# Combining expert rows and the third layer norm in one stage, four tiles at a time

## What was changed

The combine stage and the layer norm of the Mamba block become one stage, `combine_front_stage`. GpSimd issues the same 32 gathers. VectorE handles four tiles at a time: weighted additions and statistics of a tile as it arrives, aggregation of the four, and after the next four the normalization of the first four. TensorE transposes pairs of tiles over four banks instead of two, ScalarE takes four square roots instead of one and copies the columns. The clearing of semaphores keeps its place after `moe_stages`, which now ends with the expert stage, so it comes ahead of the gathers; `weight`, `gather_index` and `moe_out` are allocated by the caller.

```diff
--- before.py
+++ after.py
@@ -1118,13 +1118,29 @@
                             rest_rows(e + 1, s)
-def combine_stage(nc, x_sb, weight, gather_index, moe_out):
+def combine_front_stage(nc, x_sb, weight, gather_index, moe_out, ident, xT):
+    NQ4 = NT // 4
     with ExitStack() as ctx:
-        mem = Memory(nc, ctx, "comb")
+        mem = Memory(nc, ctx, "front2")
         part = mem.sb("part", [P, NT, TOPK, D])
+        stats, mv = mem.sb("stats", [P, NT, 6]), mem.sb("mv", [P, NT, 2])
+        rstd, std = mem.sb("rstd", [P, NT]), mem.sb("std", [P, NT])
+        xn = mem.sb("xn", [P, NT, D])
+        bank = [mem.ps(f"bank{i}", [P, BANK]) for i in range(4)]
         gathered = [mem.sem(f"gathered{i}") for i in range(NT)]
         added = mem.sem("added")
+        stats_done, aggr_done, var_done, sqrt_done, rstd_done, rows_ready, transposed, copied, split = (mem.sem(n) for n in (
+            "stats_done", "aggr_done", "var_done", "sqrt_done", "rstd_done", "rows_ready", "transposed", "copied", "split"))
+        def columns(t, part):
+            return part[:, :, 2 * t * P:(2 * t + 2) * P].rearrange("p k (j c) -> p j k c", j=2)
+        def banked(t):
+            return bank[t % 4][:, :].rearrange("p (j k c) -> p j k c", j=2, k=DK)
         with nc.Block() as block:
             @block.gpsimd
             def _(pool):
@@ -1137,29 +1153,84 @@
             @block.vector
             def _(dve):
-                for i in range(NT):
-                    dve.wait_ge(gathered[i], TOPK * 16)
-                    for k in range(TOPK):
-                        nc.vector.scalar_tensor_tensor(x_sb[:, i, :], part[:, i, k, :], weight[:, i, k:k + 1], x_sb[:, i, :],
-                                                       ALU.mult, ALU.add).then_inc(added, 1)
-                        dve.wait_ge(added, i * TOPK + k + 1)
-def moe_stages(nc, x_sb, ident, ap):
+                v = nc.vector
+                def statistics(q):
+                    for i in range(4 * q, 4 * q + 4):
+                        dve.wait_ge(gathered[i], TOPK * 16)
+                        for k in range(TOPK):
+                            v.scalar_tensor_tensor(x_sb[:, i, :], part[:, i, k, :], weight[:, i, k:k + 1], x_sb[:, i, :],
+                                                   ALU.mult, ALU.add).then_inc(added, 1)
+                            dve.wait_ge(added, i * TOPK + k + 1)
+                        v.bn_stats(stats[:, i, :], x_sb[:, i, :]).then_inc(stats_done, 1)
+                    for i in range(4 * q, 4 * q + 4):
+                        dve.wait_ge(stats_done, i + 1)
+                        v.bn_aggr(mv[:, i, :], stats[:, i, :]).then_inc(aggr_done, 1)
+                    dve.wait_ge(aggr_done, 4 * q + 4)
+                    v.tensor_scalar(rstd[:, 4 * q:4 * q + 4], mv[:, 4 * q:4 * q + 4, 1], LN_EPS, None, ALU.add).then_inc(var_done, 1)
+                def normalize(q):
+                    dve.wait_ge(sqrt_done, q + 1)
+                    v.reciprocal(rstd[:, 4 * q:4 * q + 4], std[:, 4 * q:4 * q + 4]).then_inc(rstd_done, 1)
+                    dve.wait_ge(rstd_done, q + 1)
+                    for i in range(4 * q, 4 * q + 4):
+                        v.tensor_scalar(xn[:, i, :], x_sb[:, i, :], mv[:, i, 0:1], rstd[:, i:i + 1],
+                                        ALU.subtract, ALU.mult).then_inc(rows_ready, 1)
+                def rest(t):
+                    dve.wait_ge(copied, t + 1)
+                    v.tensor_tensor(columns(t, xT[1]), banked(t), columns(t, xT[0]), ALU.subtract).then_inc(split, 1)
+                statistics(0)
+                for q in range(NQ4):
+                    if q + 1 < NQ4:
+                        statistics(q + 1)
+                    normalize(q)
+                    if q:
+                        rest(2 * q - 2)
+                        rest(2 * q - 1)
+                rest(2 * NQ4 - 2)
+                rest(2 * NQ4 - 1)
+            @block.tensor
+            def _(pe):
+                for t in range(NT // 2):
+                    pe.wait_ge(rows_ready, 2 * t + 2)
+                    if t >= 4:
+                        pe.wait_ge(split, t - 3)
+                    for j in range(2):
+                        for k in range(DK):
+                            last = nc.tensor.transpose(bank[t % 4][:, (j * DK + k) * P:(j * DK + k + 1) * P],
+                                                       xn[:, 2 * t + j, k * P:(k + 1) * P], ident[:, :])
+                    last.then_inc(transposed, 1)
+            @block.scalar
+            def _(act):
+                def root(q):
+                    act.wait_ge(var_done, q + 1)
+                    nc.scalar.activation(std[:, 4 * q:4 * q + 4], rstd[:, 4 * q:4 * q + 4], ACT.Sqrt).then_inc(sqrt_done, 1)
+                def copy(t):
+                    act.wait_ge(transposed, t + 1)
+                    nc.scalar.activation(columns(t, xT[0]), banked(t), ACT.Copy).then_inc(copied, 1)
+                root(0)
+                for q in range(NQ4):
+                    if q + 1 < NQ4:
+                        root(q + 1)
+                    copy(2 * q)
+                    copy(2 * q + 1)
+def moe_stages(nc, x_sb, ident, weight, gather_index, moe_out, ap):
     moe_in = nc.dram_tensor("moe_in", (NE * CAP + TOPK * T, D), F32, kind="Internal").ap()
-    moe_out = nc.dram_tensor("moe_out", (NE * CAP, D), F32, kind="Internal").ap()
-    with ExitStack() as ctx:
-        mem = Memory(nc, ctx, "moe")
-        weight = mem.sb("weight", [P, NT, TOPK])
-        gather_index = mem.sb("gather_index", [P, NT, TOPK], I32)
-        with ExitStack() as inner:
-            own = Memory(nc, inner, "moe_in")
-            xn = own.sb("xn", [P, NT, D])
-            xT = own.sb("xT", [P, DK, T])
-            layernorm_stage(nc, "ln1", x_sb, xn, xT, ident)
-            dispatch_stage(nc, xn, xT, weight, gather_index, ap["gating"], moe_in, ap["moe_consts"], ap["moe_spare"])
-        expert_stage(nc, ident, moe_in, moe_out, ap["moe_w1"], ap["moe_b1"], ap["moe_w2"], ap["moe_b2"])
-        combine_stage(nc, x_sb, weight, gather_index, moe_out)
+    with ExitStack() as inner:
+        own = Memory(nc, inner, "moe_in")
+        xn = own.sb("xn", [P, NT, D])
+        xT = own.sb("xT", [P, DK, T])
+        layernorm_stage(nc, "ln1", x_sb, xn, xT, ident)
+        dispatch_stage(nc, xn, xT, weight, gather_index, ap["gating"], moe_in, ap["moe_consts"], ap["moe_spare"])
+    expert_stage(nc, ident, moe_in, moe_out, ap["moe_w1"], ap["moe_b1"], ap["moe_w2"], ap["moe_b2"])
 def moe_layout(v):
@@ -2103,7 +2174,7 @@
                                            ALU.mult, ALU.add).then_inc(added, 1)
-def mamba_stages(nc, x_sb, ident, ap):
+def mamba_stages(nc, x_sb, ident, weight, gather_index, moe_out, ap):
     x_keep = nc.dram_tensor("x_keep", (T, D), F32, kind="Internal").ap()
     sums_d = nc.dram_tensor("sums_rows", (SG, NT, GH, P), F32, kind="Internal").ap()
     eac_d = nc.dram_tensor("decay_rows", (SG, NT, GC, 2, P), F32, kind="Internal").ap()
@@ -2114,9 +2185,7 @@
         cT, bnat, gm = mem.sb("cT", [P, T]), mem.sb("bnat", [P, NT, P]), mem.sb("gm", [P, NT, P])
         conv = mem.sb("conv", [P, XC + 2, CK + 1])
         acc = mem.sb("acc", [P, NT, P])
-        with ExitStack() as third:
-            xn = Memory(nc, third, "mamba_ln").sb("xn", [P, NT, D])
-            layernorm_stage(nc, "ln2", x_sb, xn, xT[0], ident, xT[1])
+        combine_front_stage(nc, x_sb, weight, gather_index, moe_out, ident, xT)
         with ExitStack() as inner:
             packed = Memory(nc, inner, "mamba_in").sb("packed", [P, T])
             mamba_front_stage(nc, x_sb, x_keep, xT, packed, (sums_d, eac_d, tabs_d), cT, bnat, gm, conv, ap, ident)
@@ -2707,9 +2776,12 @@
                          (mask[:, :], ap["edge"]), (wo[:, :, :], ap["wo"][0]))
             attention_front_stage(nc, ap["x"], x_sb, ap["ident"], ident, xT, constants)
             attention_stage(nc, x_sb, xT, ident, (w_in, wv_in, wo, rope, mask), ap["wqk"], ap["wo"], values_d)
-        moe_stages(nc, x_sb, ident, ap)
+        weight = mem.sb("weight", [P, NT, TOPK])
+        gather_index = mem.sb("gather_index", [P, NT, TOPK], I32)
+        moe_out = nc.dram_tensor("moe_out", (NE * CAP, D), F32, kind="Internal").ap()
+        moe_stages(nc, x_sb, ident, weight, gather_index, moe_out, ap)
         clear_semaphores(nc)
-        mamba_stages(nc, x_sb, ident, ap)
+        mamba_stages(nc, x_sb, ident, weight, gather_index, moe_out, ap)
         clear_semaphores(nc)
         softmoe_stages(nc, x_sb, ident, ap)
         store_stage(nc, x_sb, ap["out"])
```

## What the kernel has to compute

```python
x = x + attention(layernorm(x))
x = x + moe(layernorm(x))              # ends with: out[t] += w_eff * out_e[expert, place], two experts for each token
x = x + mamba(layernorm(x), ...)       # layernorm: (x - mean) / sqrt(var + eps) over the 256 columns
x = x + soft_moe(layernorm(x), ...)
```

## Baseline

| what | value |
|---|---|
| median of 3 runs | 3274.86 us (3269.99 to 3281.89) |
| the profiled execution: its time, its span | 3278.96 us, 3277.2 us |
| PE / VectorE (DVE) / ScalarE (ACT) / GpSimd (POOL) busy | 2771.2 / 2198.1 / 1649.6 / 1357.0 us |
| combine stage, first gather to last addition | 1494.6 to 1537.3 us of the span |
| mean granted TensorE clock over the span | 0.93 |

### Its profile

How to read it: one execution, slowest core, us unless ns; L and a number is a source line. 1 busy time by engine, 2 the same in 40 slices (tenths; PEclk the granted TensorE clock), 3 DMA queues, 4 the chain that set the end, 5 groups by cost and what they waited for, 6 DMA issues and landing times. The chain is left out here.

```text
span 3277.2 us, 49982 instructions
## 1 busy us (share of the span) xinstructions
PE 2771.2 (85%) x16112; PEld 2198.5 (67%) x16112; DVE 2198.1 (67%) x3777; ACT 1649.6 (50%) x3284; POOL 1357.0 (41%) x1263
## 2 busy tenths in 40 slices
PE   6988998999989719992469999999999982889798
PEld 5666766666667518992358888888888871556598
DVE  5666556556675426674669999999999958333354
ACT  4444434444343304440348777777787851344443
POOL 3655556556464230003026666666666652000100
PEclk9999999999999859996679999999999995899899
DMA  4000000000000033221223333333333321223222
GB/s 146 1 7 7 15 8 1 23 7 1 13 1 1 26 136 113 89 94 59 73 90 104 119 111 108 117 104 117 118 100 121 99 84 40 65 65 88 79 104 89
DMA packets 168558, 224.70 MB, mean 69 GB/s; under 512 B 12384, under 2 KB 137312, under 8 KB 163424
## 3 DMA queue, kind: packets, MB, share of 16 engines
q1 hardware_dynamic: 165216, 213.02, 19.7%
q0 software_dynamic: 3072, 8.39, 0.8%
HBM read 178.38 MB, written 42.99 MB: 68 GB/s over the span
## 5 line engine op out<-in xcount | busy, mean ns | idle before, releaser
L759 POOL TENSOR_TENSOR attn_probs<-attn_probs,attn_rinv 128x1024 f32<-128x1024 f32 (+6 forms) x256 | 355.8, 1397 | 311.4 <-DVE attn_rinv L609 302.2
L687 ACT ACTIVATE attn_probs<-attn_score,attn_nmax 128x1024 f32<-128x1024 f32 (+6 forms) x256 | 213.7, 835 | 239.8 <-DVE attn_nmax L604 233.4
L502 PE MATMUL attn_score<-attn_kT,attn_qT 128*128 128x512 f32 (+3 forms) x1248 | 309.5, 377 | 16.8 <-ACT attn_probs L687 14.2
L483 PE MATMUL attn_bank<-attn_pT,attn_V 128*128 128x512 f32 (+3 forms) x832 | 317.6, 533 | 0.9 <-ACT attn_pT L564 0.9
L751 POOL TENSOR_TENSOR attn_rs<-attn_raw,attn_in_rope 64x512 f32<-64x512 f32 x160 | 239.0, 1494 | 190.1 <-ACT attn_raw L664 183.8
L1826 ACT ACTIVATE ssm_decay<-ssm_decay,ssm_tab 128x128 f32<-128x128 f32 x1024 | 312.2, 392 | 0.0
L512 PE MATMUL attn_tbank<-main_ident,attn_probs 128*128 128x128 f32 x1376 | 204.8, 282 | 84.0 <-DVE attn_pT L562 66.6
L483 PEld LDWEIGHTS attn_bank<-attn_pT,attn_V 128*128 128x128 f32 x832 | 159.5, 196 | 151.4 <-issue 130.7
L502 PEld LDWEIGHTS attn_score<-attn_kT,attn_qT 128*128 128x128 f32 x1248 | 217.5, 191 | 55.0 <-issue 12.7
L1743 PE MATMUL ssm_ybank<-ssm_wout,ssm_yg 128*128 128x256 f32 x1024 | 245.4, 383 | 2.5 <-issue 2.5
L512 PEld LDWEIGHTS attn_tbank<-main_ident,attn_probs 128*128 128x128 f32 x1376 | 160.2, 144 | 122.9 <-issue 53.5
(11 more groups left out here) (283 smaller groups left out, 6198.6 us busy)
## 6 DMA issues: line engine op xcount, KB each, us to landing
ssm_decay<-sums_rows SPq DMA_DIRECT2D x128, 512.0 KB, 3.7
ssm_eacb<-decay_rows SPq DMA_DIRECT2D x224, 128.0 KB, 3.0
ffn_w_in<-moe_w_dram SPq DMA_DIRECT2D x16, 1024.0 KB, 5.9
logit_rows<-soft_logits SPq DMA_DIRECT2D x32, 512.0 KB, 3.2
comb_logits<-logit_rows SPq DMA_DIRECT2D x16, 1024.0 KB, 4.8
moe_in<-disp_zeros SPq DMA_DIRECT2D x4, 1280.0 KB, 8.5
ffn_rows<-moe_in SPq DMA_DIRECT2D x8, 640.0 KB, 7.0
moe_out<-ffn_result SPq DMA_DIRECT2D x8, 640.0 KB, 6.5
```

Of the source, the lines that this page charges most:

```text
L483: last = nc.tensor.matmul(out[:, q0:], V[b][:, j, :], pT[c][:, j, q0:], start=(j == 0), stop=(j == nb - 1))
L502: last = nc.tensor.matmul(score[u % 2][:, c0:c1], qp[:, i * P:(i + 1) * P], kp[:, c0:c1], start=(n == 0), stop=(n == 2))
L687: nc.scalar.activation(probs[u % NP][:, 0:keys_of(i)], score[u % 2][:, 0:keys_of(i)], ACT.Exp, bias=nmax[:, u % NP:u % NP + 1], scale=1.0, ...
L759: nc.gpsimd.tensor_tensor(row, row, rinv[:, u % NP:u % NP + 1].broadcast_to([P, keys_of(i)]), ALU.mult)\
```

## On the chip

Run time stayed within half a per cent, down by 0.36%.

| | before | after |
|---|---|---|
| median, 11 runs each | 3276.7 us (3269.29 to 3281.89) | 3264.66 us (3262.21 to 3269.04) |
| ratio, 95% interval | | 0.9964, 0.9955 to 0.9973 |
| span of the profiled execution | 3277.2 us | 3262.9 us |
| last store issued to first gather | 4.49 us | 5.45 us |
| first gather to last combination | 41.70 us | 41.73 us |

The change made the kernel faster by 12.0 us, 0.36% (0.27% to 0.45%). In the two profiled executions the span differs by 14.3 us, and the stretch that was changed by 70.76 - 56.33 = 14.43 us: all of it is there.

The account below looks back on a forecast made before the run. GpSimd was taken to pace the gathers, with VectorE's layer norm serial behind them. Cutting 24.6 to 9.3 us saves 15.3, less 1.4 for clearing, net 13.9: 3274.9 - 13.9 = 3261 us, range 3252 to 3270.

Parts of the forecast that it names:

- the overlap: Layer norm work moved under the gathers, where VectorE idles 27.2 us: 24.6 us behind the last combination become 9.3, 15.3 less.
- The path: Last combination to the Mamba front's first load: all 24.6 us lie on the path, since every next-stage projection needs transposed rows.
- What stays behind the last gather: Last combination to the next stage: 9.0 us up to the last column rest, then 0.3 us, 9.3 in all.
- The 1.9 us: Behind the last gather: two combinations, 1.0 us, plus one tile's statistics and four aggregations, about 0.9 us.
- How much fits under the gathers: VectorE during the 32 gathers: three quarters of its 18.0 us of layer norm, 13.5 us, fit into 27.2 idle us.
- The clearing of semaphores: Ahead of the first gather: clearing now costs 1.4 us there, from gaps of 1.64 us with it and 0.28 us without.
- The other side: GpSimd's gathers: busier VectorE slows each by half a microsecond, 16 us for 32, kernel 3277 us; no separate chance given.
- The prediction's base: Whole kernel before the change: 3274.9 us, from which the net gain of 13.9 us was subtracted.

## Looking back

### Why the prediction was right, and where it was off

It forecast 3261 us with a range of 3252 to 3270; 3264.66 us was measured, faster as forecast, by 12.0 us where 13.9 were expected. The gain of 0.36% has an interval of 0.27% to 0.45%, so it is not settled that it exceeds the 0.3% to which the forecast gave a chance of 0.74.

**The main cause: VectorE's layer norm work moved from behind the gathers to under them.** The stretch from the last store of the experts to the first load of the Mamba front fell from 70.76 to 56.33 us, by 14.43 us. With the new order kept but the statistics held back until the last addition it took 66.92 us, so the overlap brings 66.92 - 56.33 = 10.59 us. Nearly all of that lies behind the last combination: 19.70 us from there to the next stage without overlap, 9.15 us with it. With the old stages kept and only the clearing of semaphores moved, the stretch took 70.62 us, so the merged stage with quarters (four of the 16 tiles each) and four banks brings 70.62 - 66.92 = 3.70 us without any overlap. The forecast named only the overlap; it got this second part too, because it read the time left behind from a stage that has quarters and four banks as well. How the 3.70 us divide between the two was not tested.

**The path.** The forecast put all of the layer norm on the path, and it was there: in the profiled executions the changed stretch lost 14.43 us and the span 14.3 us. The stage behind it took 42.08 us before and 42.07 us after up to the sixtieth matmul, at the same mean granted clock of 0.70.

**What stays behind the last gather.** The forecast was 9.3 us: 1.9 us from the last combination to the last variance, estimated from instructions of the old layer norm; 7.1 us from there, read from the first stage of the program, which already ran this order; 0.3 us to the next stage. Measured were 1.78, 7.10 and 0.27 us, 9.15 in all. The 1.9 us held 0.9 us for one tile's statistics and four aggregations, but its two terms add up to 0.81 us (5.3 / 16 and 1.9 / 4); 0.78 us was measured. A stage of the same kernel that already has the order of the new one was the best source of a duration.

**How much fits under the gathers: this step was off.** The forecast said that three quarters of VectorE's 18.0 us, 13.5 us, would go under them. Its busy time there rose by 26.17 - 14.53 = 11.64 us, and its work behind them fell by only 18.39 - 8.54 = 9.85 us, since the new order adds 1.79 us of VectorE time to the whole stretch (32.92 to 34.71 us). Statistics of 15 of the 16 tiles lie under them, but only two of four quarters are normalized there and only two of eight column rests (what rounding left out of a pair of tiles) are done, since each quarter waits in the program behind the next quarter's statistics. The result did not suffer, because the time left behind had been read from a stage with the same delay, and not from this share.

**The clearing of semaphores: mis-sized.** The forecast charged 1.4 us for its move ahead of the gathers, the difference between the gap at the old clearing (1.64 us) and that at the next stage (0.28 us). The way from the last store to the first gather grew from 4.49 to 5.45 us, by 0.96 us. With the clearing moved alone the way was 5.46 us, the gap on the other side fell from 1.64 to 0.54 us, and the kernel took 3276.75 us, a ratio of 0.9997 (0.9987 to 1.0008): no effect of its place is seen. So the stretch gained 24.57 - 9.15 = 15.42 us behind the last combination, lost 0.96 us ahead of the first gather and 0.03 us in the gathers, 14.43 us in all where 13.9 were forecast.

**The other side.** The forecast's strongest rival was that a busier VectorE slows each of the 32 gathers by half a microsecond. It did not: from the first gather's start to the last one's it was 38.83 us before and 38.96 us after, 1.25 us from one to the next (38.83 / 31; the forecast's 1.3 us divides a window that also holds the landing and the additions of the last). The timeline of the changed kernel around its first two normalizations shows the most that there was:

```profile
1518.63 1.38 DVE L1177 TENSOR_SCALAR front_xn<-main_x,front_mv,front_rstd 128x256 f32<-128x256 f32 x4
1518.83 1.03 POOL L1149 DMA_INDIRECT front_part<-moe_out,main_gather_index  x1 [0.30 <-issue]
...
1520.16 1.06 POOL L1149 DMA_INDIRECT front_part<-moe_out,main_gather_index  x1 [0.30 <-issue]
...
1528.92 1.48 DVE L1177 TENSOR_SCALAR front_xn<-main_x,front_mv,front_rstd 128x256 f32<-128x256 f32 x4
1529.02 0.94 POOL L1149 DMA_INDIRECT front_part<-moe_out,main_gather_index  x1 [0.30 <-issue]
```

At the first, two gathers took 1.03 and 1.06 us in place of 0.95; at the second none did. That the normalization did it is not shown: the longer of the two began at 1520.16, after the normalizations had ended at 1520.01, and with the clearing alone moved, and no normalization beside the gathers, one of them took 1.03 us too. The Trainium skill, "SBUF — State Buffer", section "Who interferes with whom", says that a VectorE instruction with at most one SBUF input and outside its two-port modes does not contend with GpSimd, while between one in a two-port mode and GpSimd the first to issue holds the shared ports for its whole instruction and the other is blocked. In this trace one normalization takes about 0.35 us (four take 1.38 or 1.48 us), and no gather grew by more than 0.12 us, so none was held up for the whole of one; in which mode the normalizations ran, no run here shows.

**The rest of the difference.** The medians are 12.0 us apart and the profiled executions 14.3 us. The profiled execution of before (3278.96 us) lay 2.3 us above its median of 3276.7 us, and that of after lay on its median; the two distances make up the difference. In time the interval of the ratio reaches from about 9 to 15 us, so the medians agree with the 14.43 us of the stretch but do not measure it that closely. The prediction's base, the median of three runs, was 3274.86 us, 1.8 us below the later one.

### What to carry to other kernels

Where a stage paced by GpSimd's gathers is followed by one paced by VectorE, look at how idle VectorE is in the first (27 of 42.7 us here) and let it begin the second, tile by tile; first subtract the work that the new order still leaves behind the last gather. The Trainium skill, "Perfetto Trace Analysis", section "Optimization Strategy", says that regimes with different most-contended engines may gain from being interleaved; this case agrees, with 10.59 us for the overlap. For what will be left, take a stage of the same kernel that already runs the new order and read its last quarter off the timeline: 7.1 us there, 7.10 us here. An order that leaves one engine without gaps is worth having even without overlap: 3.70 us here, with VectorE idle for 0.79 us behind the last combination in place of 5.09 us with the clearing alone moved.

### What was not expected of the hardware

The gathers kept their pace beside very different amounts of VectorE work. From the start of the first to that of the last it was 38.83 us before, with 14.5 us of VectorE work between the first gather and the last combination, and 38.96 us after, with 26.2 us. With only the clearing moved it was 38.87 us (14.5 us of work), with the statistics held back 38.85 us (14.5 us), and with only statistics early 38.80 us (22.3 us).

The rest of the program varies by more than the clearing costs. Without the changed stretch the profiled spans are 3206.4 us before and 3206.6 us after, and 3205.9, 3204.5 and 3204.4 us with only the clearing moved, with the statistics held back and with only statistics early. Most of that arises ahead of the stretch, where all five kernels have the same instructions: in the same order, the last store of the experts was issued at 1490.06, 1489.60, 1489.49, 1487.11 and 1487.92 us. The times of single runs go with the mean granted TensorE clock over the run: the ten runs with only statistics early reach from 3261.96 us at 0.936 to 3277.3 us at 0.929. Why the clock differs from run to run stays open.
